# Order of the low-part subtractions, warm matmuls in the routing, and a bounds check on the scatters of an attention and mixture-of-experts kernel

### What does this kernel compute?

```python
qp = ctx @ Wq.T + bq;  kp = ctx @ Wk.T + bk            # ctx: 4 x 512 x 128
scores = (qp @ kp.T) * 128 ** -0.5 * layernorm(x)       # x: 4 x 512 x 512
scores = where(mask, -inf, scores)
x = x + tanh(g_xattn) * softmax(scores)

xf = layernorm(x).reshape(2048, 512)
top_logits, top_idx = top_k(xf @ w_gate, 2)             # 8 experts
weights = softmax(top_logits)
# for each token t and each of its two experts e:
#   h = silu(xf[t] @ wi_0[e]) * (xf[t] @ wi_1[e])       # 512 -> 256
#   y[t] += weight * (h @ wo[e])                        # 256 -> 512
x = x + tanh(g_ffn) * y
```

### Which lines change?

Five things are changed. The low part of expert 0 on GpSimd waits until the score scales of all batches are ready. The low parts of experts 6 and 7 leave GpSimd; VectorE makes those of 4 in quarters, each pair right behind the choice of a group and ahead of the use of its ranks, then 5 and 6 ahead of the first gathered tile, and 7 behind the low part of the first tile's rows. The high parts on ScalarE change their order, and two scratch places with them. In the routing, `count` is called one tile later for group 0, two warm matmuls run in each of the last six tiles and two behind them, and the 12 warm matmuls ahead of the expert stage become 24 that wait for the slot rows. The scatter gets a bounds check at the number of tokens, so slots without a token are skipped, and empty tiles other than the first no longer count as new experts.

```diff
-        C_AT, PROB_AT, SCRAP_AT = 5, (6, 7), (4, 1)
+        C_AT, PROB_AT, SCRAP_AT = 4, (6, 7), (5, 1)
...
             last.then_inc(s_hi[0], 1)
+            pool.wait_ge(s_esc, 2)
             split_low(pool, 0)
...
                 pool.indirect_dma_start(out, bass.IndirectOffsetOnAxis(ap=slot_row[:, j:j + 1], axis=0),
-                                        y_sb[:, j % 2, :], None, compute_op=ALU.add).then_inc(s_sct[j % 2], 16)
+                                        y_sb[:, j % 2, :], None, bounds_check=tokens - 1, oob_is_err=False,
+                                        compute_op=ALU.add).then_inc(s_sct[j % 2], 16)
...
-            for e in range(6, E):
-                split_low(pool, e)
...
-                    if b == 1:
-                        split_hi(1 + k // 2, k % 2)
-                    if b == 2 and k < 2:
-                        split_hi(3, k)
+                    if b >= 1 and k < 2:
+                        split_hi(b + 1, k)
+                if b == 0:
+                    split_hi(SCRAP_AT[1], 0)
+                    split_hi(SCRAP_AT[1], 1)
...
-            split_hi(4, 0)
-            split_hi(4, 1)
+            split_hi(SCRAP_AT[0], 0)
+            split_hi(SCRAP_AT[0], 1)
...
                 turn(i)
+                if i == NT - 6:
+                    pe.wait_ge(s_t2, NT - 1)
+                if i >= NT - 6:
+                    warm(bank[2], 2)
                 route(i - 1)
-                if i == NT - 6:
+                if i == NT - 5:
                     count(0)
...
             route(NT - 1)
+            warm(bank[2], 2)
             place(0)
...
-            warm(ps_y[0], 12)
             pe.wait_ge(s_wo, 16 * E)
+            pe.wait_ge(s_slot, 1)
+            warm(ps_y[0], 24)
             pe.wait_ge(s_eid, 1)
...
             choose(*GROUPS[0])
+            low_quarter(dve, 4, 0)
+            low_quarter(dve, 4, 1)
             locate(0)
...
             choose(*GROUPS[1])
+            low_quarter(dve, 4, 2)
+            low_quarter(dve, 4, 3)
             locate(1)
...
-            link(dve.scalar_tensor_tensor(out=new_group[:, 1:], in0=eid[:, 1:], scalar=E - 0.5, in1=new_group[:, 1:],
-                                          op0=ALU.is_ge, op1=ALU.max))
...
-            split_low(dve, 4)
             split_low(dve, 5)
+            split_low(dve, 6)
...
             for j in range(2):
                 prepare(j)
                 rows_lo(j)
+                if j == 0:
+                    split_low(dve, E - 1)
```

### What does the profiler show before the change?

The page is one execution under the profiler, slowest core; times in us unless marked ns, Lnnn a source line. Parts: engine busy times, 40 slices in busy tenths (PEclk is TensorE's granted clock), DMA queues, the critical chain, the costliest instruction groups (busy, mean ns, idle before and its releaser), DMA issues.

```text
span 327.9 us, 5471 instructions
## 1 busy us (share of the span) xinstructions
PE 282.2 (86%) x1327; PEld 211.6 (65%) x1327; DVE 221.2 (67%) x614; ACT 182.5 (56%) x405; POOL 148.8 (45%) x137
## 2 busy tenths in 40 slices
PE   6858789976985557999999999999999999999920
PEld 3413245656982336888888888888888888888600
DVE  0869988696889893667667666766766766776400
ACT  2793589992584321655655655665565565566400
POOL 8108076330000893355564565465556556533311
PEclk9995699995555785999999999999999999999995
DMA  6999965739951403256566656755765665664352
GB/s 182 361 360 348 348 222 217 258 129 314 373 212 9 130 0 97 39 96 128 94 108 123 117 88 121 123 95 111 127 94 110 124 109 95 121 99 51 47 65 32
DMA packets 31822, 48.19 MB, mean 147 GB/s; under 512 B 4972, under 2 KB 15984, under 8 KB 31792
## 3 DMA queue, kind: packets, MB, share of 16 engines
q0 software_dynamic: 9008, 21.14, 36.2%
q1 hardware_dynamic: 19760, 26.54, 24.2%
q10 hardware_dynamic: 3024, 0.15, 0.5%
HBM read 28.62 MB, written 19.21 MB: 146 GB/s over the span
## 4 chain that ended last, share of the span: by engine, by line
PE 71%; ACT 8%; issue 6%; DVE 6%; DMA 5%; POOLq 1%; POOL 0%; ACTq 0%; DVEq 0%; SPq 0%
PE bank L887 32%; PE bank L913 15%; PE bank L868 5%; PE bank L738 3%; DMA out_dram<-y_sb,slot_row 3%; PE bank L778 3%; PE bank L897 3%; ACT wi_hi L536 3%; PE bank L765 2%; ACT before_hi L520 2%; PE bank L728 1%; DVE stats L966 1%; PE bank L701 1%; DMA xg<-normed_rows,slot_row 1%; PE bank L748 1%
## 5 line engine op out<-in xcount | busy, mean ns | idle before, releaser
L443 POOL DMA_INDIRECT out_dram<-y_sb,slot_row x39 | 65.4, 1677 | 87.3 <-ACT y_sb L665 57.7
L1260 DVE TENSOR_TENSOR wo_lo<-wo_sb,wo_hi 128x512 fp32r<-128x512 f32 x76 | 49.2, 689 | 44.8 <-ACT wo_hi L650 44.8
L650 ACT ACTIVATE wo_hi<-wo_sb 128x512 fp32r x76 | 43.8, 623 | 42.6 <-PE bank L913 38.4
L435 POOL DMA_INDIRECT xg<-normed_rows,slot_row x39 | 40.9, 1048 | 48.0 <-DMA normed_rows<-extra 36.6
L887 PE MATMUL bank<-wi_hi,xgT_hi 128*128 x156 | 47.4, 426 | 0.9 <-ACT xgT_hi L633 0.9
L887 PE MATMUL bank<-wi_lo,xgT_hi 128*128 x156 | 44.4, 408 | 0.0
L887 PE MATMUL bank<-wi_hi,xgT_lo 128*128 x156 | 43.3, 400 | 0.0
L301 POOL TENSOR_TENSOR wi_lo<-wi_sb,wi_hi 128x512 fp32r<-128x512 f32 x24 | 31.9, 1354 | 20.5 <-ACT wi_hi L536 15.2
L640 ACT ACTIVATE gate<-bank 128x256 f32<-128x256 f32 x39 | 15.0, 386 | 42.0 <-PE bank L887 42.0
L887 PEld LDWEIGHTS bank<-wi_lo,xgT_hi 128*128 128x128 f32 x156 | 30.6, 196 | 7.3
L887 PEld LDWEIGHTS bank<-wi_hi,xgT_lo 128*128 128x128 f32 x156 | 29.8, 192 | 7.1
(11 more groups left out here) (161 smaller groups left out, 472.3 us busy)
## 6 DMA issues: line engine op xcount, KB each, us to landing
wi_sb<-in_L_ffn_wi_dram SPq DMA_DIRECT2D x16, 512.0 KB, 9.6
normed_rows<-wo_sb SPq DMA_DIRECT2D x4, 1024.0 KB, 4.3
out_dram<-wo_sb SPq DMA_DIRECT2D x4, 1024.0 KB, 7.7
wo_sb<-in_L_ffn_wo_dram SPq DMA_DIRECT2D x8, 512.0 KB, 7.3
wo_sb<-in_x_dram SPq DMA_DIRECT2D x3, 1024.0 KB, 10.7
before_hi<-in_ctx_dram SPq DMA_DIRECT2D x4, 256.0 KB, 9.3
wo_sb<-in_x_dram SPq DMA_DIRECT2D x2, 512.0 KB, 6.2
xg<-normed_rows,slot_row POOLq DMA_INDIRECT x39, 4.3
```

The lines of the kernel that those rows point to most:

```text
L435: pool.indirect_dma_start(xg[:, q, :], None, rows, bass.IndirectOffsetOnAxis(ap=slot_row[:, j:j + 1], axis=0)).then_inc(s_g[q], 16)
L443: pool.indirect_dma_start(out, bass.IndirectOffsetOnAxis(ap=slot_row[:, j:j + 1], axis=0), y_sb[:, j % 2, :], None, compute_op=ALU.add).th ...
L650: act.activation(wo_hi[:, c, :], wo_sb[:, bass.ds(e, 1), c, :].rearrange("p a d -> p (a d)"), ACT.Copy).then_inc(s_woh, 1)
L1260: dve.tensor_tensor(wo_lo[:, c, :], wo_sb[:, bass.ds(e, 1), c, :].rearrange("p a d -> p (a d)"), wo_hi[:, c, :], ALU.subtract).then_inc(s_ ...
```

### How long did it take before?

| | us |
|---|---|
| median of 3 runs | 329.94 (329.07 to 331.03) |
| the profiled execution | 329.69, its span 327.9 |
| PE busy | 282.2 (86%) |
| DVE busy | 221.2 (67%) |
| ACT busy | 182.5 (56%) |
| POOL busy | 148.8 (45%) |

### What was predicted before the run?

TensorE was taken as full from 130 to 300 us and untouched there, with gains ahead and behind: 329.9 - 5.5 - 1.5 - 6 - 2 + 1 = 315.9 us, range 311 to 321.

### What happened to the run time?

The kernel now needs 3.5% less time.

The changed kernel took 318.25 us (median of 4 runs, 315.46 to 319.60); the kernel before took 329.50 us beside it (4 runs, 328.20 to 331.03). The ratio is 0.965, with a 95% interval from 0.956 to 0.973: faster by 3.5%. The profiled execution took 319.6 us, its span is 317.8 us, 10.1 us under that of before.

A forecast was written before the change was run, and what follows sets the result against it.

The forecast's parts named there:

- The start of the expert stage: Expert stage start: without GpSimd's subtractions for experts 6 and 7 first inter comes 5.5 us earlier; full clock gives 1.5 more.
- The end: Last scatters: without waits the last one starts earlier and, with nothing to write, lands sooner; 6 us, at least 4.8.
- The routing: Routing: added warm matmuls and the later count, 1 us of loss, between about 0.5 gained and about 3 lost.
- the forecast's worse case: Routing, if warm matmuls don't lift the clock: six pairs of 0.86 us less filled idle time cost about 3 us.
- The attention: Upstream: GpSimd's first subtraction moved behind the score scales gains 1 us, ScalarE's earlier high parts 1 us.
- The rival: a dearer scatter: All 39 tiles: the bounds check makes GpSimd's scatter 3.9 instead of 1.7 us, time about 342 us; chance of slower 0.04.

### Why the forecast of 315.9 us came near the measured 318.25 us

The main cause of the gain is two parts of the change: VectorE no longer stalls behind GpSimd at the start of the expert stage, and the scatters skip rows without a token while the empty tiles no longer wait for each other. Put alone on the kernel before, these gave 317.1 us, a ratio of 0.964 to the kernel before, against 0.965 for the whole change. What else was changed nets to about nothing: it earned some 2 us in the attention and lost about as much in the routing. The measured time lies 2.35 us above the forecast and inside its range of 311 to 321 us.

**The start of the expert stage: right mechanism, sizes too large.** The forecast said that without GpSimd's 9.87 us of subtraction the first inter (the first tile's gated hidden values) comes 5.5 us earlier, and that 24 warm matmuls give the first products the full clock for another 1.5 us, taken from 1 to 2, 7 us in all. With the low parts of experts 6 and 7 put back on GpSimd, VectorE's small operation took 7.14 us again instead of 0.22, and from the first gather to the first inter it was 17.5 us, against 17.8 before, 13.7 in the changed kernel and 12.6 to 13.4 in the five other variants that were run without that work on GpSimd. So the stall was worth 4 to 5 us there. The 5.5 us are neither the forecast's own difference, 9.08 - 0.2 - 2.7 = 6.2 us, nor TensorE's idle time of 5.36 us, and of that idle time 1.49 us stayed in every kernel without the stall: VectorE has other work ahead of the first inter.

From the first inter to the first scatter it took 10.6 us before and 10.2 in the changed kernel, but 8.1 to 8.7 us in those five. So the clock's part is real, about 2 us, but it is earned in the second tile, and the forecast's cause for it failed. The 24 warm matmuls did give the first tile full clock: from its turn to the turn of the first inter it took 7.6 to 7.7 us, against 9.3 us with 12. They paid for it by holding the tile back, by 2.0 us in the changed kernel, where they ran for 8.21 us. With 12 of them in the changed kernel the whole stretch from the first gather to the first scatter was 22.0 us, and with 12 placed as before and the stall gone 21.9, against 24.0 in the changed kernel. The second tile's products followed TensorE's wait for the first inter: before, it was idle for 5.36 us and ran them at a granted clock of 0.50; with the stall put back it was idle for 5.27 us and ran them at 0.50; in the six kernels without the stall it was idle for 1.49 us and ran them at 1.00 in five. The sixth is the profile of the changed kernel, with 0.51 and 2.00 us for the first four products instead of 1.18; why is open. In that profile the whole stretch gained 4.4 us, over the six kernels on the mean 6.4 us.

The Trainium skill ("SBUF — State Buffer", SBUF: two separate sides) says that a VectorE operation in a fast two-port mode, or with two SBUF inputs against a GpSimd operation that reads SBUF, shares a port pair with GpSimd, which one of them holds for a whole instruction while the other is fully blocked. This trace agrees for small operations early in the kernel: three that took 0.17 us elsewhere took 1.19 to 1.26 us beside GpSimd's subtractions of 1.27 us each. The operation of 9.08 us goes beyond that rule, as it waited for the whole series of eight; there the measurement decides.

**The end: right sum, and the forecast gave too much of it to the waits.** The forecast gave 6 us: 4.8 because without the waits of the empty tiles the last scatter starts earlier, near 3.2 us after the start of the last down projection, and 1.2 because it lands sooner with nothing to write. Measured were 5.3 us from that product to the end (16.1 to 10.8 us), and 0.6 us ahead of it. With the waits put back but the bounds check kept it took 12.4 us; with both undone 16.3. So, as long as the waits are there, the check alone brings 3.9 us, because an empty tile's scatter, with nothing to write, lands in 2.7 us instead of 4.4 or more, and each of the last scatters waits for such a landing; dropping the waits then adds 1.6 us. Told by what moved in the changed kernel, the last scatter starts 4.2 us earlier (4.8 in the forecast) and the end follows it 1.7 us sooner (1.2). The last scatter started 4.4 us after the product, since its rows had to be copied first and GpSimd then took 1.7 us more to start it.

**The routing: the loss was there, and its size was too small.** For the two warm matmuls in each of the last six tiles and the two behind them the forecast allowed 1 us of loss, between a gain of 0.5 if the warm matmuls lifted the clock and a loss of 3 if not. In the tiles the clock stayed at 0.50; behind them it rose, to 0.67 from 95 to 105 us in the changed kernel, where TensorE was busy for half of the time, and this bought nothing that the stretch shows. The stretch from the last store of rows to the first gather grew from 29.1 to 30.2 us in the changed kernel, and to 31.0 on average over five kernels with the pairs. Without the pairs it was 28.1 us and the kernel took 312.05 us, a ratio of 0.946 against 0.965. Each pair adds 0.85 us to a tile of a chain in which TensorE is already the bound. So the pairs cost about 3 us, the size of the forecast's worse case; about 1 us of it was won back by what else was changed there.

**The attention: about right.** The forecast took 2 us from GpSimd's later start and ScalarE's order. From the first VectorE statistics to the last store of gather rows it was 55.2 and 55.0 us with the old order, and 51.2 to 53.8 us (mean 52.8) in six kernels with the new: 2.3 us. The three operations ahead of the score scales fell from 1.19 to 1.26 us each to 0.17, but three behind them now take 0.97 to 1.19 us, as the forecast feared. TensorE's granted clock from 20 to 40 us was 0.71 and 0.58 in the two kernels with the old order and 0.82 to 0.91 in the six with the new, so part of the gain may be clock. How it divides between the two reorderings and the clock was not tried apart.

**The rival: a dearer scatter.** It was put at 342 us, if a scatter took GpSimd 3.9 us. It takes 1.63 us where it took 1.68, and the tiles still follow each other every 4.83 us.

Added up for the profile of the changed kernel, the start gave 4.4 us instead of 7, the end with the 0.6 us ahead of it 5.9 instead of 6, the routing cost 1.1 instead of 1, the attention gave 1.4 instead of 2, and 0.6 was lost because the first VectorE statistics started later. That is 10.1 us in the spans, against 14.0 forecast: the errors between the terms did not cancel but all went the same way, and the largest is the start's. Sizes did cancel inside the term of the end, where the wait was held too dear and the landing too cheap; that its sum is right is in part luck. With the means over all kernels that share a part, 6.4 us at the start, 2.3 in the attention and 1.9 lost in the routing, the sum is 12.7 us.

### What carries over to other kernels?

Look for a short VectorE operation with an absurd duration beside a series on GpSimd, and price it by the time that the next engine idles for it, less what it idles there anyway, here 5.4 less 1.5 us for work worth 0.2. Warm matmuls put into a chain that TensorE already bounds cost time of the chain, here about 3 us for seven pairs of 0.85 us, and must lift the clock of bound work to be worth anything; read the granted clock and the pace of the real products after adding them, and take them out if the pace did not move. Where scatters are chained by waits, shortening each landing may be worth more than dropping the waits, so undo one at a time before crediting either.

### What did the runs show of the hardware that was not expected?

- A VectorE operation may wait for much more than one GpSimd instruction. Early in the kernel before, three operations got in between successive GpSimd subtractions, 1.19 to 1.26 us each. The one on the second gathered tile, which also writes an accumulator, started at 113.33 and ended at 122.41 us, when the last of GpSimd's eight subtractions ended (122.39 us); with the work put back it did the same, from 118.89 to 126.03 us beside a series that ended at 126.01. Why it never got in between is open.
- TensorE stayed at half clock through a stretch in which it was never idle: from 80 to 95 us it was busy for 15.00 of 15 us at a granted clock of 0.50, in the kernel before, and in the changed kernel with warm matmuls in each tile.
- A scatter all of whose rows are skipped still takes GpSimd 1.55 us and lands 2.7 us after its start, against 4.4 us at least for one that writes.
- The first VectorE statistics start anywhere from 21.2 to 27.2 us between profiles of kernels that are alike up to there, so a single pair of spans can hide or fake several us.
